# Cross-attention and experts on eight cores: attention outputs folded and divided by features, four head pairs at once

### Which function is being tuned?

```
x = x + tanh(g_xattn) * attention(layernorm(x), ctx, ctx)   # B=4, S=512, D=256, T=1601 context rows, fp32
#   16 heads of 16: q @ wq + bq, k @ wk + bk, v @ wv + bv
#   softmax(q k^T / 4) v, divided by the sum, then @ wo + bo
x = x + tanh(g_ffn) * experts(layernorm(x))
#   8 experts, 256 -> 1024 -> 256 with relu, gates by entmax (alpha 1.5) over 8 logits
```

### What was edited?

The copies of all pairs are kept (seven places, the eighth reuses the first). Nothing is turned to tokens. Once four pairs are there, each is multiplied by two constant matrices as stationary operand, one that adds even and odd tiles and leaves the 32 value rows, and one that writes the sum of the exponentials of the head into each of its 16 rows. Four pairs fill 128 partitions, by features. VectorE takes the reciprocal of the sums, multiplies, adds the bias of v, and forms the two parts. This is done for pairs 0 to 3 within the last pair and for pairs 4 to 7 at the end. The order of the remaining items, of the weight pieces on ScalarE, of the first half of the output projection (now ahead of the last weighted sums) and the numbers of filler matmuls change as well.

```
-        ITEM_PLAN = ((1, 1), (0, 1), (0, 0), (1, 0), (1, 1), (1, 0), (1, 1))
-        NORM_AT, TURNED_AT = 2, 5
+        ITEM_PLAN = ((1, 0), (1, 0), (1, 1), (0, 1), (1, 0), (1, 1), (1, 0))
+        FOLD_AT = 3
...
-            queue = with_turn(g + 1, units(g + 1, LEAD, UNITS)) if g + 1 < NG else []
+            queue = units(g + 1, LEAD, UNITS) + (units(g + 2, 0, TURN_AFTER) or [None] * TURN_AFTER) \
+                + [("turn", g + 1)] + units(g + 2, TURN_AFTER, LEAD) if g + 1 < NG else []
...
-            if g:
-                steps[NORM_AT][0].insert(0, ("output", g - 1))
-                if g % GK == 0:
-                    steps[TURNED_AT][1].append(("attn", g // GK - 1))
+            if g == NG - 1:
+                for k in range(KT - 1):
+                    steps[FOLD_AT][0].append(("fold", k))
...
-        W_FIRST = 2
+        W_FIRST, W_STEPS = 2, (2, 5)
...
-        WARM_START, WARM_TURN, WARM_NORM, WARM_SPLIT = 80, 7, 32, 4
+        WARM_START, WARM_COPY, WARM_TURN, WARM_NORM, WARM_SPLIT = 80, 5, 11, 32, 4
...
-                    if g:
-                        eng.wait_ge(S_("slot_made"), pos_of["output", g - 1] + 1)
-                    eng.activation(o_sb[:, :], pv_acc[:, 0:S], ACT.Copy).then_inc(S_("o_copied"), 1)
+                    if g >= NO:
+                        eng.wait_ge(S_("slot_made"), pos_of["fold", (g - NO) // GK] + 1)
+                    eng.activation(o_sb[:, g % NO, :], pv_acc[:, 0:S], ACT.Copy).then_inc(S_("o_copied"), 1)
...
-                        if g >= W_FIRST and step % 2 == 0 and piece < PIECES:
+                        if g >= W_FIRST and step in W_STEPS and piece < PIECES:
...
-                def divide(g):
-                    item = ("output", g)
+                def divide(k):
+                    item = ("fold", k)
+                    eng.wait_ge(S_("sums_made"), k + 1)
+                    eng.reciprocal(rec[:, :], slot_of(item)[:, 512:512 + S]).then_inc(S_("rec_made"), 1)
+                    eng.wait_ge(S_("rec_made"), k + 1)
                     eng.wait_ge(S_("slot_made"), pos_of[item] + 1)
...
+                    eng.tensor_tensor(divided[:, :], slot_of(item)[:, 0:S], rec[:, :], ALU.mult)\
+                       .then_inc(S_("o_divided"), 1)
+                    eng.wait_ge(S_("o_divided"), k + 1)
+                    eng.tensor_scalar(aT_hi[:, k, :], divided[:, :], cols_c[:, BV + k:BV + k + 1], None, ALU.add)\
+                       .then_inc(S_("attn_hi"), 1)
...
-                    eng.scalar_tensor_tensor(aT_lo[:, k, :], slot_of(item)[:, 0:S], cols_c[:, BV + k:BV + k + 1],
+                    eng.scalar_tensor_tensor(aT_lo[:, k, :], divided[:, :], cols_c[:, BV + k:BV + k + 1],
...
+                def fold_output(k):
+                    item = ("fold", k)
                     wait_slot(item)
...
+                    for at, fold, done in ((512, fold_sum, S_("sums_made")), (0, fold_v, S_("slot_made"))):
+                        for n, g in enumerate(range(GK * k, GK * k + GK)):
+                            if at:
+                                eng.wait_ge(S_("o_copied"), g + 1)
+                            w = HG * DK
+                            last = eng.matmul(slot_of(item)[w * n:w * n + w, at:at + S],
+                                              fold[:, :, :].rearrange("p h c -> p (h c)"), o_sb[:, g % NO, :],
+                                              start=True, stop=True)
+                        last.then_inc(done, 1)
...
+                for k in range(KT - 1):
+                    out_project(k)
                 for gs in range(sum(PV_AFTER, [])[-1] + 1, NG * STEPS):
                     weigh_v(gs)
                 warm_rows = wo_hi[:, 0, :]
-                turn_output(NG - 1)
-                for k in range(KT - 1):
-                    out_project(k)
-                turn_attn(KT - 1)
+                stay_warm(WARM_COPY, bank[3], warm_rows)
+                fold_output(KT - 1)
                 stay_warm(WARM_TURN, bank[3], warm_rows)
                 out_project(KT - 1).then_inc(S_("o_projected"), 1)
```

More of the change, by code:

```diff
@@ L94, in flamingo_rows @@
         ident = buf(es, "ident", [128, 128])
-        fold = buf(es, "fold", [128, HG * STRIP])
+        fold_v = buf(es, "fold_v", [128, HG, DK])
+        fold_sum = buf(es, "fold_sum", [128, HG, DK])
         ident_r = buf(es, "ident_r", [128, 128], f32r)
@@ L116, in flamingo_rows @@
         v_sb = buf(es, "v_sb", [128, TN, H, VC])
-        o_sb = buf(es, "o_sb", [128, S])
-        a_st = buf(es, "a_st", [128, ST, D])
         aT_hi = buf(es, "aT_hi", [128, KT, S], f32r)
@@ L123, in flamingo_rows @@
         mpad = buf(es, "mpad", [128, ST, HG, HR_], f32r)
-        rec = buf(es, "rec", [128, ST, HG])
+        rec = buf(es, "rec", [128, S])
+        divided = buf(es, "divided", [128, S])
         xs, zz, z2, gate, mean, tau_k, root, size_r, half_c = [
@@ L130, in flamingo_rows @@
         tau, total = [buf(es, n, [128, ST, 1]) for n in ("tau", "total")]
-        gT = buf(es, "gT", [E, S])
+        gT = rec[0:E, :]
         early = ExitStack()
@@ L158, in flamingo_rows @@
         q_st = buf(att, "q_st", [128, NG, S], f32r)
+        NO = NG - 1
+        o_sb = buf(att, "o_sb", [128, NO, S])
         prob = [buf(att, f"prob{i}", [128, PAR, HG, S]) for i in range(PR)]
@@ L239, in flamingo_rows @@
         assert not waiting
-        ITEM_PLAN = ((1, 1), (0, 1), (0, 0), (1, 0), (1, 1), (1, 0), (1, 1))
-        NORM_AT, TURNED_AT = 2, 5
+        ITEM_PLAN = ((1, 0), (1, 0), (1, 1), (0, 1), (1, 0), (1, 1), (1, 0))
+        FOLD_AT = 3
         GK = NG // KT
         def group_items(g):
-            queue = with_turn(g + 1, units(g + 1, LEAD, UNITS)) if g + 1 < NG else []
+            queue = units(g + 1, LEAD, UNITS) + (units(g + 2, 0, TURN_AFTER) or [None] * TURN_AFTER) \
+                + [("turn", g + 1)] + units(g + 2, TURN_AFTER, LEAD) if g + 1 < NG else []
             steps = []
             for first, second in ITEM_PLAN:
-                steps.append((queue[:first], queue[first:first + second]))
-                queue = queue[first + second:]
+                here, queue = queue[:first + second], queue[first + second:]
+                steps.append(([item for item in here[:first] if item], [item for item in here[first:] if item]))
             assert not queue
-            if g:
-                steps[NORM_AT][0].insert(0, ("output", g - 1))
-                if g % GK == 0:
-                    steps[TURNED_AT][1].append(("attn", g // GK - 1))
+            if g == NG - 1:
+                for k in range(KT - 1):
+                    steps[FOLD_AT][0].append(("fold", k))
             return steps
@@ L260, in flamingo_rows @@
         THROUGH = PRO + [item for steps in ITEMS for first, second in steps for item in first + second] \
-            + [("output", NG - 1), ("attn", KT - 1)]
+            + [("fold", KT - 1)]
         pos_of = {item: i for i, item in enumerate(THROUGH)}
-        LAST_OUTPUT = pos_of["output", NG - 1]
+        LAST_FOLD = pos_of["fold", KT - 1]
         def slot_of(item):
-            return slot[0] if pos_of[item] >= LAST_OUTPUT else slot[pos_of[item] % 2]
+            return slot[0] if pos_of[item] >= LAST_FOLD else slot[pos_of[item] % 2]
         def score_bank(gs, h):
@@ L273, in slot_needs @@
             p = pos_of[item]
-            return p if p >= LAST_OUTPUT else p - 1
+            return p if p >= LAST_FOLD else p - 1
         def raw_chunk(c):
@@ L455, in _ @@
                 eng.tensor_copy(ident_r[:, :], ident[:, :]).then_inc(S_("ident_made"), 1)
-                eng.tensor_tensor(fold[:, :], ident[:, 0:HG * STRIP], ident[:, HG * STRIP:128], ALU.add)\
+                of_tile = [ident[:, HG * STRIP * n:HG * STRIP * (n + 1)].rearrange("p (h c) -> p h c", h=HG)
+                           for n in range(PAR)]
+                eng.tensor_tensor(fold_v[:, :, :], of_tile[0][:, :, 0:DK], of_tile[1][:, :, 0:DK], ALU.add)\
+                   .then_inc(S_("ident_made"), 1)
+                eng.tensor_tensor(fold_sum[:, :, :], of_tile[0][:, :, DK:VC].broadcast_to([128, HG, DK]),
+                                  of_tile[1][:, :, DK:VC].broadcast_to([128, HG, DK]), ALU.add)\
                    .then_inc(S_("ident_made"), 1)
@@ L570, in _ @@
                                .then_inc(S_("exp_made"), 1)
-                        for item in ITEMS[g][step][1]:
-                            if item[0] == "attn":
-                                attn_hi(item[1])
                         if g and step == LAG_V - 1:
                             copy_output(g - 1)
-                        if g >= W_FIRST and step % 2 == 0 and piece < PIECES:
+                        if g >= W_FIRST and step in W_STEPS and piece < PIECES:
                             expert_hi(0, piece)
@@ L579, in _ @@
                 copy_output(NG - 1)
-                attn_hi(KT - 1)
                 for k in range(KT):
@@ L706, in maxima_in @@
                         prepare_routes()
```

(32 more changed lines are left out.)

### Where does the old version spend its time?

The page is one execution under the profiler, slowest core; times in us unless marked ns, Lnnn a source line. Parts: engine busy times, 40 slices in busy tenths (PEclk is TensorE's granted clock), DMA queues, the critical chain, the costliest instruction groups (busy, mean ns, idle before and its releaser), DMA issues.

```text
span 220.2 us, 4855 instructions; the slowest of 8 cores (218.6 to 220.2 us)
## 1 busy us (share of the span) xinstructions
PE 209.7 (95%) x1867; PEld 167.0 (76%) x1867; DVE 159.6 (72%) x330; ACT 152.9 (69%) x314; POOL 37.0 (17%) x54
## 2 busy tenths in 40 slices
PE   8988899999999999998899999999999999999994
PEld 8978678455455454554338999999999999999994
DVE  0755697898979888895014398798699787878652
ACT  3585133878899987876871398887688888888540
POOL 9379620000000505043100100500000000000000
PEclk9999699999999999999999999999999999999999
DMA  6953663749800001400500005555554655000001
GB/s 148 278 160 109 245 237 149 303 153 255 362 0 3 0 0 27 167 4 0 179 15 1 3 0 191 195 191 193 191 170 156 243 191 192 12 3 0 0 3 48
DMA packets 6791, 26.27 MB, mean 119 GB/s; under 512 B 1288, under 2 KB 2832, under 8 KB 4720
## 3 DMA queue, kind: packets, MB, share of 16 engines
q1 hardware_dynamic: 6768, 25.96, 34.4%
HBM read 19.98 MB, written 0.26 MB: 92 GB/s over the span
## 4 chain that ended last, share of the span: by engine, by line
PE 84%; DMA 4%; DVE 4%; ACT 4%; SPq 2%; issue 2%; DVEq 0%
PE psum L1123 21%; PE psum L1141 21%; PE psum L1058 12%; PE psum L985 8%; PE psum L1045 8%; PE psum L927 6%; DMA ctx_raw<-in_ctxT 3%; DVE mx L682 3%; PE psum L920 2%; PE psum L1011 2%; ACT prob L567 2%; PE psum L1000 1%; DMA k_st<-kp_lo 1%; PE psum L1070 1%; SPq L365 1%
## 5 line engine op out<-in xcount | busy, mean ns | idle before, releaser
L682 DVE TENSOR_REDUCE mx<-psum 128x2 f32<-128x800 f32 (+2 forms) x64 | 61.0, 990 | 10.0 <-PE psum L985 9.9
L567 ACT ACTIVATE prob<-psum 128x512 f32<-128x512 f32 (+1 forms) x112 | 57.2, 564 | 12.7 <-PE psum L1045 10.7
L755 DVE TENSOR_TENSOR w_lo<-w_raw,w_hi 128x512 fp32r<-128x512 f32 x56 | 38.4, 686 | 11.9 <-ACT w_hi L545 11.8
L545 ACT ACTIVATE w_hi<-w_raw 128x512 fp32r<-128x512 f32 x64 | 40.2, 628 | 0.0
L1141 PE MATMUL psum<-w_hi,h_hi 128*128 128x256 f32 x128 | 36.2, 282 | 0.0
L1141 PE MATMUL psum<-w_hi,h_lo 128*128 128x256 f32 x128 | 35.9, 280 | 0.0
L1141 PE MATMUL psum<-w_lo,h_hi 128*128 128x256 f32 x128 | 35.8, 280 | 0.0
L1058 PE MATMUL psum<-prob,v_sb 128*17 128x256 f32 (+1 forms) x416 | 35.0, 385 | 0.6 <-ACT prob L567 0.3
L1123 PE MATMUL psum<-xT_hi,w_hi 128*128 128x256 f32 x128 | 33.2, 282 | 0.0
L602 ACT ACTIVATE r_sb<-psum,cols_c 128x256 f32<-128x256 f32 x64 | 30.2, 472 | 4.1 <-PE psum L1123 3.0
L1123 PE MATMUL psum<-xT_hi,w_lo 128*128 128x256 f32 x128 | 32.9, 280 | 0.0
(11 more groups left out here) (143 smaller groups left out, 283.8 us busy)
## 6 DMA issues: line engine op xcount, KB each, us to landing
w_raw<-in_W SPq DMA_DIRECT2D x16, 1024.0 KB, 5.6
k_st<-kp_hi SPq DMA_DIRECT2D x14, 200.2 KB, 2.2
k_st<-kp_lo SPq DMA_DIRECT2D x7, 200.2 KB, 2.4
ctx_raw<-in_ctxT SPq DMA_DIRECT2D x2, 400.0 KB, 8.0
q_st<-qp_hi SPq DMA_DIRECT2D x4, 128.0 KB, 2.1
ctx_raw<-in_ctxT SPq DMA_DIRECT2D x1, 402.0 KB, 4.0
ctx_raw<-in_ctxT SPq DMA_DIRECT2D x1, 399.0 KB, 9.5
wk_raw<-in_wk SPq DMA_DIRECT2D x1, 256.0 KB, 4.2
```

What stands on the lines that cost most here:

```text
L545: eng.activation(dst, raw, ACT.Copy).then_inc(S_("we_hi"), 1)
L567: eng.activation(prob[gs % PR][0:r, 0:len(tiles), h, :], score_bank(gs, h)[0:r, 0:S * len(tiles)] .rearrange("p (n s) -> p n s", s=S), ACT ...
L682: eng.tensor_reduce(mx2[:, g % 2, st, :, c], slot_of(item).rearrange("p (h t) -> p h t", h=HG)[:, :, 0:real_width(c)], AX.X, ALU.max).then ...
L755: eng.tensor_tensor(dst, raw, hi.bitcast(fp32), ALU.subtract).then_inc(S_("we_lo"), 1)
```

### How long did it take before?

| what | before |
|---|---|
| median of three | 222.0 us |
| the profiled execution, its own time | 221.94 us |
| its span, slowest core | 220.2 us (cores 218.6 to 220.2) |
| granted TensorE clock, mean by core | 0.992 to 1.0 |
| TensorE matmuls busy | 209.7 us, 95% |
| VectorE busy | 159.6 us, 72% |
| ScalarE busy | 152.9 us, 69% |
| GpSimd busy | 37.0 us, 17% |

### Faster or slower?

The edit saved 1.1% of the run time.

The changed kernel takes 219.61 us (median of four, 219.36 to 219.81) beside 221.94 us for the kernel before (median of four, 221.67 to 223.21); the ratio is 0.9891 with a 95% interval of 0.9865 to 0.9917. 218.0 us were forecast, with a range that holds the result; the gain is 2.3 us where 4.0 us were forecast.

A forecast was written before the change was run, and what follows sets the result against it. The prediction took attention as bound by three almost equally loaded engines, TensorE nearly always busy. -5.1 + 0.6 + 0.2 = -4.3 us takes 222.0 to 217.7 us, leaned up to 218.0 us, range 215.8 to 220.3 us.

The forecast's parts named there:

- the end of attention: Tail from last copy to residual: 3.8 us expected to become 3.4 us, one fold and four VectorE operations replacing four handovers.
- The pairs' gain: Six attention pairs between the first and seventh copy: 0.85 us less each, 5.1 us in all.
- the removal of the fold by token and the division: In each attention pair, TensorE's fold and VectorE's reciprocal and multiplication go: about 0.6 us less a pair.
- the order and the spread of the weight pieces: In the attention pairs, new item order and weight pieces over four pairs instead of two: another 0.25 us less a pair.
- The last pair: Last attention pair: fold of the first four pairs shows 0.6 us, early output projection half delays the copy about 0.6 us.
- The halves: Last pair's two costs: fold of the first four pairs, 0.6 us; first output projection half ahead of last weighted sum, 0.6 us.
- the case for a slower kernel: Attention: scores wait 1 us in each of seven pairs, tail reciprocal takes 2 us; near 225 us; slower by over 1%: 0.05.
- fewer handovers: Tail of attention: four handovers between TensorE, VectorE and ScalarE become one fold and four VectorE operations; 3.8 us to 3.4 us.
- The expert stage: Stage after attention: claimed untouched by the change.
- the feared case: Strongest way to a slower kernel: 1 us waits in seven pairs plus a 2 us tail reciprocal, ending near 225 us.
- The other half: Attention pairs: maxima's turn behind VectorE's queue makes the next pair's scores wait 1 us in each of seven pairs.
- the plain sum of -4.3 us: Whole kernel: -5.1 us for six pairs, +0.6 us for the visible fold, +0.2 us net for tail and delayed copy.

### Why was the prediction right on the direction and too high on the gain?

**The main cause of the measured outcome.** The six pairs between the first and the seventh copy of the output went from 58.91 to 53.35 us, 5.56 us less, because the fold by token and the division left every pair and because the remaining items were put in an order that lets TensorE use the room. TensorE was busy 57.09 us in these pairs before and 52.94 us after, and idle 1.8 us before and 0.4 us after. 2.9 us came back as cost behind them: 1.08 us in the last pair, 1.34 us at the end of attention (all but 0.05 us of it the reciprocal, which took 1.76 us), 0.46 us from the residual to the end.

**The pairs' gain was forecast as 5.1 us, and measured as 5.56 us; its parts were not right, and that the sum came near is luck.** The forecast gave 0.6 us a pair to the removal of the fold by token and the division, and 0.25 us a pair to the order and the spread of the weight pieces.

- With only the new fold, the six pairs became 2.52 us shorter, not 3.6 us: 0.38 us in a pair without weight pieces, 0.08 to 0.09 us in the two pairs that hold four pieces each, and 1.20 us in the fourth pair. From that one the turn of four pairs back to features went as well, which the forecast did not count.
- With only the order and the spread, they became 1.39 us shorter, near the 1.5 us forecast, but not by 0.25 us each: 1.12 us lie in the sixth pair, where TensorE had been idle for 0.86 us ahead of a turn that stood too close behind its last maximum. The first five pairs gained 0.27 us together.
- The other 1.65 us of the six pairs appear only with both, and the forecast had no term for it.

The new fold alone, with the old order, made the kernel slower than before: 223.1 us, ratio 1.0038 (1.0016 to 1.006). TensorE then had 3.1 us less to do in the six pairs but was idle for 2.4 us, still waiting twelve times for a VectorE maximum, and the costs behind the pairs outweighed the rest. Putting the new order in, with the weight pieces left in their old places, took another 2.45 us off the six pairs and gave 220.0 us; the spread of the pieces is worth 0.6 us more of them.

**The last pair was forecast 1.2 us longer, and was 1.08 us longer.** The halves were 0.6 and 0.6 us in the forecast. With the first half of the output projection put back behind the last fold, the pair went from 9.05 to 8.26 us and the kernel took 218.98 us. So that half's place costs 0.8 us, and the fold of the first four pairs, less the output that left the last pair, only 0.3 us. The reciprocal of those four pairs also takes 1.76 us, but VectorE has little else to do there.

**The step that failed is the end of attention: forecast 0.4 us shorter, measured 1.34 us longer.** The forecast put one fold and four VectorE operations in a row in the place of four handovers between engines. The term that was mis-sized is the reciprocal among the four: it had no price of its own in the forecast's sum, and 2 us stood only in the case for a slower kernel. It took 1.76 us. With a copy of the same shape in its place (the division left out) the copy took 0.42 us, the stretch from the last copy to the residual went from 5.10 to 3.81 us, and the kernel took 218.3 us. Before, the reciprocals were 128x4, on tokens by heads; with features on partitions the same sum stands in 16 rows and has to be inverted once in each. On the chain that ends attention, 1.3 us were spent on that.

The saving of 0.4 us from fewer handovers did not come either: even with the copy the stretch was 3.81 us, beside 3.76 us in the kernel before. From VectorE's first operation to the residual it became 0.2 us shorter, and from the last copy to that operation 0.2 us longer, because the fold started later behind the copy. Five filler matmuls, whose results nobody reads, stand in front of the fold now; whether they delay it stays open.

The Trainium skill, page "VectorE: DVE Perf Modes", section "First, the fixed hardware budget", says that the reciprocal is a hardware iterative divide with a repeat count of 8. The trace agrees that it costs several times as much as a copy, and the size is decided by the measurement: 1.76 us to 0.42 us.

**The expert stage was forecast unchanged, and the stretch from the residual to the end is 0.46 us longer.** From the first to the last group of hidden units it takes 89.7 us in the kernel before and with the order alone, and 90.1 to 90.2 us in the changed kernel and the four others that have the new fold. The first matmul of each group, before and after (median duration in ns between the slashes, then first and last start):

```profile
L1123 PE MATMUL psum<-xT_hi,w_hi x128: 276/280/384, 124.2 to 213.9; 128*128 128x256 f32 x128
```

```profile
L1110 PE MATMUL psum<-xT_hi,w_hi x128: 276/281/384, 121.5 to 211.6; 128*128 128x256 f32 x128
```

It goes with the new fold or its buffers; what in them does it was not tried and stays open.

**Of the feared case one half came.** The 2 us for the reciprocal were near the 1.76 us measured. The other half did not come: the turn of the maxima two steps before a pair's end was to make each next pair's scores wait 1 us. The waits that name the addition of the maxima are 2.1 us in five times over six pairs, and they stand before units, not before scores.

Beside the plain sum of -4.3 us, the end of attention came out 1.7 us worse and the stretch behind it 0.5 us worse, the six pairs 0.5 us and the last pair 0.1 us better. The remaining 0.4 us lie before the first copy, where the cores of one kernel differ by 1.6 to 2.2 us.

### What carries over to other kernels?

When three engines are almost equally loaded, taking an item out of a fixed order pays only what the next constraint leaves; lay the order out anew in the same edit, and judge it by the idle time of the busiest engine in that stage. Look at the stages one by one, too: here one of six pairs held 1.1 us that an average had spread over all. An operation whose price the trace shows only at a tiny size has no known price at a large one: measure it before moving it onto a serial end. Work put in front of the last producer of a chain is not free because that engine has gaps elsewhere; here it delayed the last copy by 0.8 us.

### What was not expected of the hardware?

- VectorE's reciprocal takes 178 ns on 128x4 and 1758 ns on 128x256, both from PSUM; a line through the two, an estimate, gives (1758 - 178)/252 = 6.3 ns an element in a partition. A copy of 128x256 from PSUM takes 0.42 us.
- The fold's sixteen matmul instructions of 256 columns, on 128x32 weights, that write four strips of 32 partitions are done in 1.07 us (112.33 to 113.40 us), while eleven filler matmuls of 256 columns on 128x128 weights take 1.58 us. The Trainium skill, page "TensorEngine Tiling (Array Packing)", section "Key Properties", says that different tiles can load weights and multiply in parallel; the trace agrees.
- The expert stage, whose matmuls the change does not touch, lengthened by 0.4 to 0.5 us with the new fold in every run that had it.
